# A masked-maximum layer: the second code matmul of each half unit one slot later

**Profile.** One profiled execution on the slowest core, in us unless ns is written; L12 is line 12 of the kernel. 1 busy time (PEld: TensorE's weight loads), 2 busy tenths in 40 slices (PEclk: granted clock), 3 DMA queues, 4 the chain that ended last, 5 costly groups with the idle time before them and its releaser, 6 DMA issues. The chain is left out here.

```text
span 1295.1 us, 24935 instructions
## 1 busy us (share of the span) xinstructions
PE 1138.3 (88%) x9291; PEld 731.4 (56%) x9291; DVE 1134.6 (88%) x1443; ACT 878.6 (68%) x1142; POOL 66.1 (5%) x59
## 2 busy tenths in 40 slices
PE   3899999999899999899999465599998999999993
PEld 0334444444344444334444153599998998999893
DVE  5998988989889889879898277899999999999996
ACT  4756655555556555445553035799999999999993
POOL 3930000000000000000000004000000000000000
PEclk9999999999999999999999778799999999999997
DMA  8655454535344545334420007102501430241000
GB/s 269 214 168 162 138 168 136 165 120 174 114 159 138 177 126 167 117 115 163 132 82 2 2 1 284 44 2 99 197 33 50 150 146 17 100 180 51 18 2 18
DMA packets 36997, 148.90 MB, mean 115 GB/s; under 512 B 6644, under 2 KB 11380, under 8 KB 30708
## 3 DMA queue, kind: packets, MB, share of 16 engines
q1 hardware_dynamic: 36856, 147.02, 33.8%
HBM read 111.22 MB, written 35.72 MB: 113 GB/s over the span
## 5 line engine op out<-in xcount | busy, mean ns | idle before, releaser
L1138 PE MATMUL psum<-vals,hmat 128*128 128x165 f16 x4096 | 430.4, 236 | 41.9 <-DVE hmat L1204 26.3
L1141 PE MATMUL psum<-vals,mask 128*128 128x132 f16 x2048 | 422.1, 221 | 0.0
L560 DVE TENSOR_TENSOR acc<-psum,acc 128x1024 f32<-128x1024 f32 x256 | 313.2, 1224 | 48.7 <-PE psum L319 36.5
L1138 PEld LDWEIGHTS psum<-vals,hmat 128*128 128x128 f16 x4096 | 316.3, 97 | 53.6 <-DVE hmat L1204 31.3
L319 PE MATMUL psum<-pick,hparts 128*128 128x512 f16 x1024 | 265.1, 381 | 0.8 <-DVE pick L541 0.6
L256 ACT CAST rest_code<-psum 128x512 f16<-128x512 f32 x256 | 151.1, 590 | 161.1 <-PE psum L338 161.1
L350 PE MATMUL psum<-rest_pick,hparts 128*128 128x512 f16 x1024 | 251.4, 379 | 4.4 <-DVE acc L569 4.4
L248 ACT CAST code<-psum 128x512 f16<-128x512 f32 x256 | 150.0, 586 | 134.3 <-PE psum L304 125.3
L1161 ACT ACTIVATE step<-wh,dbig 128x1024 bf16<-128x1024 f32 x200 | 210.6, 1139 | 8.6 <-DVE hmat L1210 8.6
L1161 ACT ACTIVATE step<-srow,dbig 128x1024 bf16<-128x1024 f32 x200 | 210.3, 1138 | 9.0 <-PEq L943 5.8
L1141 PEld LDWEIGHTS psum<-vals,mask 128*128 128x128 f16 x2048 | 203.2, 99 | 0.0
(11 more groups left out here) (142 smaller groups left out, 763.6 us busy)
## 6 DMA issues: line engine op xcount, KB each, us to landing
adjs<-in_adj_t SPq DMA_DIRECT2D x128, 512.0 KB, 3.8
mask_t_dram<-mask_t SPq DMA_DIRECT2D x32, 1024.0 KB, 6.7
mask<-mask_t_dram SPq DMA_DIRECT2D x16, 2048.0 KB, 7.2
srow<-s_dram SPq DMA_DIRECT2D x4, 1024.0 KB, 5.3
wh<-s_dram SPq DMA_DIRECT2D x4, 1024.0 KB, 10.6
out_x<-wh SPq DMA_DIRECT2D x4, 512.0 KB, 3.2
last_row<-rest_code SPq DMA_DIRECT2D x64, 1.0 KB, 2.2
xs<-in_x SPq DMA_DIRECT2D x1, 256.0 KB, 3.0
```

What stands on the lines that cost most here:

```text
L560: nc.vector.tensor_tensor(acc_of(u), near_ps[s % 2], acc_of(u), ALU.max).then_inc(maxed, 1)
L1138: nc.tensor.matmul(banks[b][:, k * CH:(k + 1) * CH], m[:, k, b * P:(b + 1) * P], vals[:, c, 2 * a + k, :], start=(c == 0 and k == 0), stop ...
L1141: last = nc.tensor.matmul(banks[b][:, 2 * CH:CO], mask[:, c, b * P:(b + 1) * P], vals[:, c, 2 * a:2 * a + 2, CB:CH], start=False, stop=(c ...
```

**Timings so far.**

| what | value |
|---|---|
| time, median of 3 runs | 1296.35 us (1296.34 to 1298.52) |
| the profiled execution's own time | 1296.84 us |
| its span | 1295.1 us |
| PE busy | 1138.3 us (88%) |
| DVE busy | 1134.6 us (88%) |
| ACT busy | 878.6 us (68%) |

**Computes.**

```python
h = relu(layernorm(x))
mask = adj != 0                                   # 4096 x 4096, about 1 entry in 256 set
vals = max(where(mask[:, :, None], h[None], min), axis=1)
x = x + where(any(mask, axis=1), vals, 0)         # layer 0
h = relu(layernorm(x))
x = x + attention(h, adj, W, a)                   # layer 1
```

**Modification.** In each half unit the second of the four code matmuls and its eviction move from the end of slot 0 to slot 1, behind that slot's four gathers and ahead of its rest codes. The first, third and fourth stay where they are. TensorE's and ScalarE's loops are changed alike; no instruction is added or removed.

```diff
 # ScalarE
                             half, j = s // 4, s % 4
-                            if j == 0:
-                                code_out(t + 1, 4 * half)
+                            if j < 2:
+                                code_out(t + 1, 4 * half + j)
                             if j == 2:
                                 code_out(t + 1, 4 * half + 3)
                             if s >= 2:
                                 rest_code_out(t, s - 2)
                             else:
                                 rest_code_out(t - 1, s + 6)
-                            if j < 2:
-                                code_out(t + 1, 4 * half + 1 + j)
+                            if j == 1:
+                                code_out(t + 1, 4 * half + 2)
 # TensorE
                             near(t, s)
-                            if j == 0:
-                                make_code(t + 1, 4 * half)
+                            if j < 2:
+                                make_code(t + 1, 4 * half + j)
                             if j == 2:
                                 make_code(t + 1, 4 * half + 3)
...
                             if j > 0:
                                 gather_rest(t - 2 + half, 1 - half, j - 1)
-                            if j < 2:
-                                make_code(t + 1, 4 * half + 1 + j)
+                            if j == 1:
+                                make_code(t + 1, 4 * half + 2)
```

**Effect.** Change in run time: -2.7%.

The changed kernel takes 1262.71 us (median of 4 runs, 1261.12 to 1264.17) against 1297.0 us for the kernel before beside it: the ratio is 0.9731, 95% interval 0.9719 to 0.9743, or 34.3 us less. The profiled execution has a span of 1259.5 us, 35.6 us less.

The account below looks back on a forecast made before the run. TensorE, held by the single code bank, was taken to bound the first layer: 64 half units by 0.58 us give at most 37 us, three quarters kept, 28 us, so 1268 us, range 1257 to 1284.

Parts of the forecast that it names:

- The place of the loss: First layer: TensorE sets the pace; the second code waits about 0.58 us per half unit while ScalarE empties the code bank.
- The fit: Slot 1's four gathers, 0.86 us, put the second code 1.51 us after the first; the bank needs 1.22.
- The sum: First layer: 37 us at most from closing the holes, three quarters kept, 28 us, landing at 1268 us.
- The quarter: Part of the 37 us that VectorE, needing 351.09 us of every 400, would take back; 28 us kept.
- the gain of 12 us: What is left of the gain if VectorE has no slack to follow TensorE: some 12 us, at 1284 us.
- The count: Number of half units with the hole: 64, by 0.58 us each, 37 us at most.
- The way to slower: Second code's eviction ahead of rest eviction, gathers waiting for maxima: 64 holes 0.2 us larger, 1309 us; slower given 0.05.

**Why the prediction was right, and which term was mis-sized.**

The main cause: TensorE sets the pace of the first layer, and its in-order stream stood still for 0.58 us in each half unit (four slots, in which four codes are made) until ScalarE had emptied the only code bank. The change puts the four gathers of the next slot into that time, and a half unit goes from 9.99 to 9.42 us. The kernel went from 1297.0 to 1262.7 us.

- The place of the loss. It was said that the second code starts 0.58 us later than it could, once per half unit, and that TensorE, not VectorE, holds the pace. This is shown. When a hole of the same form was put back one code later and the gathers were left early, a half unit took 9.85 us and the kernel 1284.4 us. When the hole was closed by moving the first code up instead, with slot 1's gathers still late, a half unit took 9.42 us again and the kernel 1266.8 us. With two gathers in the hole in place of four, it was 9.56 us and 1274.2 us. It is the distance between two users of the bank that counts, not which work runs early.
- The fit. It was said that the second code would start 1.51 us after the first, where the bank needs 1.22. It starts 1.51 us after it, without a wait, and the rest codes behind it do not wait either.
- The sum. At most 37 us were seen (64 half units by 0.58 us), of which VectorE was to take back a quarter; that leaves 28 us, and 34.3 were measured. The quarter is the term that was mis-sized, and no row had given it, nor the gain of 12 us that was kept for a VectorE without slack (1284 us). VectorE took back next to nothing. A plain half unit gained 0.57 us of 0.58, and most of those with a leftover gained as much (11.89 to 11.32 us). VectorE followed by giving up idle time: it was idle 48.9 us of 400 before and 31.4 after, and its wait for the gathers fell from 18.7 to 5.7 us. Even at 9.28 us per half unit, with the fourth code moved as well, VectorE kept up.
- The count. It was taken as 64 half units, a little high: unit 0's codes are made ahead of the loop, so 62 half units have the hole, and 62 by 0.57 is 35.3 us. The last code of the layer starts 36.1 us earlier; 1.0 of that was there before any moved matmul ran, since a transfer at the start landed later in the profiled run before, and 35.1 are left. That 1.0 us is luck of the run: the start of unit 1's first code, 26.12 before and 25.12 with the change, lies between 25.09 and 26.09 in the four kernels of the experiments.
- The way to slower. One half of it was that the second code's eviction would newly stand ahead of its slot's rest eviction on ScalarE. It is not new: ScalarE's sequence of instructions is the same in both kernels, since the slot boundary between the two lines in the loop means nothing to it. Only TensorE's order changed. Listing the two sequences would have removed this half beforehand. The other half was that the earlier gathers would wait for VectorE's maxima; among the changed kernel's waits in 400 us there is none of a slot's gathers on VectorE.

The width of a matmul's place, the 0.215 us from one start to the next for 512 columns, carried each of these sums. The Trainium skill, page "TensorE: Matmul & The Clock Gate", section "Back-to-back issue gap", gives about 216 ns for an isolated matmul of this size at the full clock, and about 131 ns for a stream of weight loads and matmuls. The trace shows the first figure and not the second: this stream loads weights for every matmul (1775 loads beside 1776 matmuls in 400 us, at a granted clock of 1.00, the 2.4 GHz level), and its matmuls start 0.215 us apart.

**What to carry to other kernels.**

When two matmuls use one PSUM bank and another engine empties it between them, count the matmuls that stand between in the stream and compare their time with the turn of the bank (1.22 us here for 512 columns, against 0.215 us a matmul). Here six and five fitted without a wait, four left a hole of 0.14 us and two one of 0.58 us. Independent work that is already in the stream can fill the hole, and here it did from either side; moving the first code up instead of the second one down gave the same half unit, but a kernel some 4 us slower. Before moving a user of a shared buffer, look for its rare users too: the leftover fetches took back what filling the last hole had won.

**What the runs showed of the hardware that was not expected.**

The half units repeat almost exactly. Most plain ones took 9.99 us before, 9.42 with the change, 9.85, 9.56 and 9.28 us in the experiments, and the differences follow the count of matmul places between two users of the bank. The row of the profile makes the wait look smaller than it is: it lists 0.41 us of idle before the second code where the stream lost 0.58 us, because a matmul is listed with 0.38 us, about 0.17 us longer than the 0.215 us after which the next one starts.
